# Another order of work in the last group of a fused recurrent and adapter kernel

### Which function is being tuned?

```python
def _L3_cond_ref(x, ada_emb, base_up, base_down, ln_gamma, ln_beta, W1, bias1, W2, bias2):
    ...
    a1, b1, a2, b2 = [t.reshape(B, D, R) for t in jnp.split(w, 4, axis=-1)]
    u = jnp.einsum('btd,bdr->btr', x, a2)
    mid = jnp.einsum('btd,dl->btl', x, base_down) + jnp.einsum('btr,blr->btl', u, b2)
    mid = jax.nn.gelu(mid, approximate=False)
    v = jnp.einsum('blr,btl->btr', b1, mid)
    out = jnp.einsum('btl,kl->btk', mid, base_up) + jnp.einsum('bkr,btr->btk', a1, v)
    return x + out
...
    x = x + _L2_cond_ref(...)      # its result is called x3 in the kernel
    x = x + _L3_cond_ref(x, cond_1024, ...)
```

### Which lines change?

Only what follows the second-last group is changed. TensorE does the k = 0 terms of W_down of both batches of the last group once the first half of x3 is there, and the k = 1 terms behind the rank product u. ScalarE writes the seed of the first batch before the Gelus. TensorE does W_up of the first batch once that batch's Gelu is done, then the rank product v, then W_up of the second batch. ScalarE copies the first batch to y and VectorE the second, and both stores wait until both copies are done.

```diff
-            def store(g):
+            def store(g, last=False):
                 for q in range(GB):
-                    sp.wait_ge(y_done, g * GB + q + 1 + FREE)
+                    sp.wait_ge(y_done, g * GB + (GB if last else q + 1) + FREE)
...
-            for par in range(2):
-                store(GROUPS - 2 + par)
+            store(GROUPS - 2)
+            store(GROUPS - 1, last=True)
...
             outputs(GROUPS - 2, 0)
-            ranks_in(GROUPS - 1)
-            hidden_layer(GROUPS - 1, 1)
-            up_seeds(GROUPS - 1, 1)
-            ranks_out(GROUPS - 1)
-            outputs(GROUPS - 1, 1)
+            last = GROUPS - 1
+            ranks_in(last)
+            up_seed(last, 1, 0, (y_done, last * GB + FREE))
+            hidden_layer(last, 1)
+            up_seed(last, 1, 1, (mid_done, last * GB + GB))
+            ranks_out(last)
+            act.wait_ge(y_stored[0], last * 16 + 1)
+            act.wait_ge(out_pre, last * GB + 1)
+            act.activation(y[:, 0].rearrange("p h t -> p (h t)"), banks[UP[1][0]][:], ACT.Copy).then_inc(y_done, 1)
...
             scan_unit(GROUPS - 1, 1, 1)
+            last = GROUPS - 1
+            dve.wait_ge(y_stored[1], last * 16 + 1)
+            dve.wait_ge(out_pre, last * GB + 2)
+            dve.tensor_copy(y[:, 1].rearrange("p h t -> p (h t)"), banks[UP[1][1]][:]).then_inc(y_done, 1)
...
-            def dense(bank, q, weights, moving, first):
+            def dense(bank, q, weights, moving, first, parts=range(HALVES)):
                 for m in range(HALVES):
-                    for k in range(HALVES):
+                    for k in parts:
...
-            for par in range(2):
-                g = GROUPS - 2 + par
-                down_ranks(g, par)
-                down(g, par, RANK_LOADS * (GROUPS // 2))
-                up_ranks(g, par)
-                up(g, par)
+            down_ranks(GROUPS - 2, 0)
+            down(GROUPS - 2, 0, RANK_LOADS * (GROUPS // 2))
+            up_ranks(GROUPS - 2, 0)
+            up(GROUPS - 2, 0)
+
+            last = GROUPS - 1
+            third = lambda k, q: x3[:, 1, k, q]
+            pe.wait_ge(x3_done, last * 2 + 1)
+            dense(DOWN[1][0], 0, wdown, third, True, (0,))
+            pe.wait_ge(y_done, (last - 1) * GB + 1 + FREE)
+            dense(DOWN[1][1], 1, wdown, third, True, (0,))
+            down_ranks(last, 1)
+            for q in range(GB):
+                dense(DOWN[1][q], q, wdown, third, False, (1,))
+            pe.wait_ge(u_done, last + 1)
+            pe.wait_ge(rank_loaded[1], RANK_LOADS * (GROUPS // 2))
+            ranks(1, DOWN[1], 1, u_s, mid_pre)
+            pe.wait_ge(mid_done, last * GB + 1)
+            pe.wait_ge(up_seeded, last * GB + 1)
+            dense(UP[1][0], 0, wup, lambda k, q: mid[:, q, k], False)
+            up_ranks(last, 1)
+            pe.wait_ge(up_seeded, last * GB + 2)
+            dense(UP[1][1], 1, wup, lambda k, q: mid[:, q, k], False)
+            pe.wait_ge(v_done, last + 1)
+            ranks(1, UP[1], 0, v_s, out_pre)
```

### Where does the old version spend its time?

The page is one execution under the profiler, slowest core; times in us unless marked ns, Lnnn a source line. Parts: engine busy times, 40 slices in busy tenths (PEclk is TensorE's granted clock), DMA queues, the critical chain, the costliest instruction groups (busy, mean ns, idle before and its releaser), DMA issues.

```text
span 956.0 us, 96701 instructions
## 1 busy us (share of the span) xinstructions
PE 903.3 (94%) x42718; PEld 718.7 (75%) x42718; DVE 842.7 (88%) x3138; ACT 595.6 (62%) x2607; POOL 217.5 (23%) x430
## 2 busy tenths in 40 slices
PE   6899999999999999999999997599999999999995
PEld 5799999999999999999999993255555555555554
DVE  3799999999989998999999994999999999999992
ACT  3577777777777777777777772345555554555552
POOL 0011111111111111111111112234333444343340
PEclk9999999999999999999999999889999999999998
DMA  5031331231010010110100101001000000010001
GB/s 182 26 103 48 125 115 55 96 115 36 27 36 27 25 38 25 33 31 27 36 27 27 36 16 25 5 1 50 25 25 25 25 25 25 25 49 25 25 25 44
DMA packets 38005, 41.46 MB, mean 43 GB/s; under 512 B 5088, under 2 KB 31200, under 8 KB 36832
## 3 DMA queue, kind: packets, MB, share of 16 engines
q1 hardware_dynamic: 36832, 40.55, 13.2%
q10 hardware_dynamic: 1152, 0.66, 0.2%
HBM read 32.28 MB, written 8.91 MB: 43 GB/s over the span
## 4 chain that ended last, share of the span: by engine, by line
PE 51%; DVE 34%; issue 9%; ACT 3%; DMA 1%; DVEq 0%; ACTq 0%; SPq 0%
PE bank L776 19%; PE bank L829 17%; PE bank L761 12%; DVE arena L694 11%; DVE early L713 4%; DVE early L704 4%; DVE none_h L625 4%; ACT cand_kept L405 3%; DVE early L717 2%; DVE early L711 2%; DVE early L698 2%; DVE early L692 2%; PE bank L937 1%; PE bank L954 1%; PE bank L908 1%
## 5 line engine op out<-in xcount | busy, mean ns | idle before, releaser
L290 POOL TENSOR_TENSOR x<-x_f,h_f 128x64 f32 x256 | 85.0, 332 | 500.0 <-PE bank L776 498.9
L937 PE MATMUL bank<-x,wl 128*128 (+1 forms) x384 | 182.5, 615 | 0.9 <-DVE rank_rows L671 0.9
L761 PE MATMUL bank<-x_ahead,early 128*32 128x64 f32 x8256 | 171.8, 220 | 4.1 <-ACT bank L363 2.0
L829 PE MATMUL bank<-none_h,early 128*32 128x32 f32 x8192 | 154.2, 199 | 14.7 <-DVE none_h L625 3.4
L776 PE MATMUL bank<-early,none_h 128*32 128x64 f32 x4096 | 165.7, 223 | 0.8 <-issue 0.8
L405 ACT ACTIVATE cand_kept<-bank 128x32 f32<-128x32 f32 x512 | 99.1, 201 | 98.8 <-PE bank L829 98.8
L625 DVE TENSOR_TENSOR_SCAN none_h<-zero_z,cand_kept 128x64 f32<-128x64 f32 x512 | 123.1, 282 | 35.4 <-ACT cand_kept L405 6.7
L829 PEld LDWEIGHTS bank<-none_h,early 128*32 128x32 f32 x8192 | 116.8, 110 | 37.6 <-DVE none_h L625 32.8
L761 PEld LDWEIGHTS bank<-x_ahead,early 128*32 128x32 f32 x8256 | 140.2, 110 | 5.3 <-DMA x_ahead<-in_x 2.8
L937 PEld LDWEIGHTS bank<-x,wl 128*128 128x128 f32 x384 | 69.2, 192 | 89.1 <-issue 89.1
L829 PE MATMUL bank<-rh_f,early 128*32 128x32 f32 x8192 | 130.2, 199 | 1.8 <-issue 1.6
(11 more groups left out here) (105 smaller groups left out, 1608.5 us busy)
## 6 DMA issues: line engine op xcount, KB each, us to landing
x_ahead<-in_x SPq DMA_DIRECT2D x130, 64.0 KB, 1.8
x_in<-in_x SPq DMA_DIRECT2D x32, 256.0 KB, 2.6
arena<-in_w SPq DMA_DIRECT2D x8, 1024.0 KB, 6.3
out<-y SPq DMA_DIRECT2D x32, 256.0 KB, 2.4
rank_rows<-in_bias_rows SPq DMA_DIRECT2D x1, 1024.0 KB, 6.2
arena<-scratch SPq DMA_DIRECT2D x64, 16.0 KB
early<-in_cx SPq DMA_DIRECT2D x1, 768.0 KB, 4.5
early<-in_wx SPq DMA_DIRECT2D x1, 768.0 KB, 6.5
```

Of the source, the lines that this page charges most:

```text
L290: pool.tensor_tensor(x2[:, :, :, s], x1_f[:, u % LOOP], h1_f[:, u % 2], ALU.add).then_inc(x2_done, 1)
L761: mm = pe.matmul(out[32 * j:32 * j + 32], weights(k, j, m), moving(k), start=False, stop=False, tile_position=(0, 32 * j), skip_group_chec ...
L829: mm = pe.matmul(out[32 * j:32 * j + 32], weights(k, j, m), moving(k), start=False, stop=k == 1, tile_position=(0, 32 * j), skip_group_che ...
L937: mm = pe.matmul(banks[(at + 2 * par) % 4][:], wl2[:, k, mat, unit], x2[:, k, bass.ds(p * GB, GB), :].rearrange("p q t -> p (q t)"), start ...
```

### How long did it take before?

| what | value |
|---|---|
| median of 3 runs | 956.68 us (956.67 to 960.65) |
| the profiled execution, its own time | 957.81 us |
| its span | 956.0 us |
| mean granted TensorE clock | 0.987 |
| TensorE matmul busy | 903.3 us, 94% |
| VectorE busy | 842.7 us, 88% |
| ScalarE busy | 595.6 us, 62% |

### Did it help?

New time over old: 0.9964, so close to no change.

| what | before | changed |
|---|---|---|
| median of 22 runs each | 957.71 us (953.90 to 960.65) | 954.94 us (950.54 to 957.38) |
| ratio | | 0.9964, interval 0.9954 to 0.9974 |
| the profiled execution, its own time and span | 957.81 us, 956.0 us | 952.06 us, 950.3 us |
| mean granted TensorE clock | 0.987 | 0.989 |

The change makes the kernel 0.36% faster. That is 3.4 us of 957.71 us, and the interval reaches from 2.5 to 4.4 us. The ratio is not that of the two medians, which differ by 2.77 us; the means of the same runs, 954.50 and 957.98 us, do give 0.9964. The two profiled spans differ by 5.7 us, more than the change is worth, so the last group has to be read from an event that both kernels share, the start of its rank product u, which follows VectorE's last unit of x3 in both.

The account below looks back on a forecast made before the run. The prediction took the last group's chain, where nothing overlaps after VectorE finishes x3 and TensorE and ScalarE take turns, to set the end. It summed 3.1 + 0.5 - 0.1 = 3.5 us to 953.2 us, predicting 953.3 us, range 952.5 to 955.3.

Parts of the forecast that it names:

- The first step: Last group, rank product u to Gelus: half of W_down in TensorE's idle time, the rest at full clock, saves 3.1 us.
- the loss from a fallen clock: Last group: if the clock drops all the same, about 1.3 us of the gain is lost, giving 954.5 us.
- The reason given for the clock to stay up: Before the last rank product u: idle cut to about 1.8 us keeps full speed, since a 1.17 us pause did no harm.
- The second step: Last group, Gelu to W_up: first batch starts behind one Gelu, but the v product joins TensorE's chain; 0.5 us gained.
- The third step: Kernel end: VectorE's parallel copy ends about 0.45 us sooner, but both stores wait for both copies; 0.1 us lost.
- The rival named: Last group: new bursts and pauses keep TensorE at half speed, costing some 9 us, 962.2 us; chance 0.02 for over 0.5% slower.

### Why the prediction held, point by point

The prediction was 953.3 us (its sum gave 953.2), within 0.5% of 956.68 us, by a gain of 3.5 us in three terms. Measured were a ratio of 0.9964 (0.9954 to 0.9974), which is 3.4 us, and medians of 954.94 us beside 957.71 us for the kernel before, in the same series, 2.77 us apart.

The main cause: in the last group every step waits for the one before, and this chain ends the kernel. TensorE stood still for 3.73 us ahead of it, waiting for the second half of x3, and then did the whole of W_down with its clock at half speed at first. The change does the half of W_down that needs only the first half of x3 in that idle time. With this part alone the kernel had a ratio of 0.9960 (0.9947 to 0.9973), and from the rank product u to the Gelus it took 3.66 us instead of 6.76 us; with W_down put back whole into the changed kernel the ratio was 0.9990 (0.9973 to 1.0008) and the stage 8.45 us.

- **The first step, 3.1 us saved between the rank product u and the Gelus: held, 3.11 us in the profiles.** The stage took 3.65 or 3.66 us in all four traces whose kernels keep the early half. It has two pieces. With the early half of W_down done and thrown away, so that only its activity was left, the stage took 5.38 us: the clock gives 1.38 us against the profile of the kernel before. Keeping the work gives the other 1.72 us (5.38 - 3.66).
- **The size of the clock's piece was read from one execution, and it varies.** With W_down whole behind the same pause of 3.73 us, its sixteen matmuls took 4.66 us in one trace and 6.35 us in another, and 6.32 us behind a pause of 3.12 us, where they take 3.72 us at a granted clock of 1.00. Against these traces the clock's piece was 1.4 to 3.1 us, where the prediction put the loss from a fallen clock at 1.3 us, and the whole stage saves 3.1 to 4.8 us. Two of the three traces with the fallen clock lie at the upper end, but the whole time speaks for the lower: with the early half thrown away the ratio was 0.9990 (0.9979 to 1.0000), which is 1.0 us from the clock, between 0.0 and 2.0. The Trainium skill ("TensorE: Matmul & The Clock Gate", "What's actually happening") says that the monitor which sets the clock looks at activity in a rhythm of its own, not started by the kernel, so that the same kernel shows different numbers of slow matmuls; the traces agree that the loss varies (4.66 and 6.35 us behind equal pauses), but none shows the rhythm.
- **The reason given for the clock to stay up was too thin, and the pause it was given for did not come: here the number held in part by luck.** The prediction expected a pause of 1.8 us between the early half and the rank product, and argued that a pause of 1.17 us had done no harm. In the changed kernel's trace the pause was 0.30 us, because the second-last group's W_up ran at half clock and took 5.19 instead of 3.72 us. That happened behind a pause of 1.97 us for the Gelus, so a pause of that length can cost the clock: W_up behind it took 5.2 to 5.4 us in four traces (the changed kernel and three variants) and 3.72 us in two (the kernel before, and the changed kernel with W_down whole). It cost nothing, because VectorE's x3 sets when the last group starts. With that earlier pause filled with matmuls whose result nobody reads, W_up took 3.72 us, the pause ahead of the rank product 1.20 us, and the stage still 3.65 us, in one execution. With the same filling in the kernel before, the pause ahead of the rank product was 3.12 us, the clock fell, and the stage took 8.42 us. A pause of 1.8 us at that very place was not seen in any trace.
- **The second step, 0.5 us from the new order of W_up: held, 0.42 us.** From the start of the Gelus to the end of the last matmul it is 6.20 instead of 6.62 us; the four traces with the new order have 6.19 to 6.21 us, and the four with the old order 6.61 or 6.62 us. W_up of the first batch starts 0.65 us after the Gelus start, instead of 1.83 us, but the rank product v, which had been hidden in that wait, now takes 0.57 us of the chain, and W_up in two bursts takes 3.85 us of it, from start to next start, instead of 3.65 us: 1.18 - 0.57 - 0.20 = 0.41, and the last 0.01 us is rounding. The prediction had left out the cost of the two bursts.
- **The third step, 0.1 us lost at the end: right in direction, 0.2 us measured.** The prediction had the second copy done about 0.45 us sooner with VectorE beside ScalarE; by the traces it was done 0.84 us after the last matmul instead of 1.17 us, 0.33 us sooner. VectorE's copy takes 0.69 us, ScalarE's 0.60 us, and both stores wait for the slower one. The first store was issued 0.87 us after the last matmul, and 0.71 us after it with the copies and waits of before put back, where the last group's end took 4.60 instead of 4.83 us. The last store follows 0.6 us behind the first in either case, so that the second copy's earlier end is worth nothing. This is read from single traces: the whole time of that kernel, a ratio of 0.9976 (0.9966 to 0.9986), can't tell 0.2 us. The Trainium skill ("VectorE: DVE Perf Modes", "Specifications") puts ScalarE nearer to PSUM than VectorE; the trace has ScalarE faster, 0.60 against 0.69 us for the same 128x512 copy out of a bank, but it doesn't show that the placement is the reason.
- **The rival named, a clock at half speed through the whole last group and 962.2 us: did not come.** The granted clock was 1.00 from the rank product u to the last matmul.

What stays open: in the three traces without an early half of W_down, eight matmuls at the start of the tail took 6.2 us, and in the five with the early half, kept or thrown away, they took 4.7 to 5.2 us; the slow W_up of the second-last group also went with the early half, in the four of those five traces that had the pause. Both places lie ahead of anything the change touches. It may be chance in eight single executions; a systematic gain of 1.5 us there on top of 3.3 us would be 4.8 us, more than the 2.5 to 4.4 us of the measured interval. With the early half thrown away it would be 1.5 us on top of 1.4 us, 2.9 us in all, where the whole time gave 1.0 us (0.0 to 2.0). Both speak against a systematic gain and leave its cause, if there is one, open.

### What carries over to other kernels?

Where TensorE waits for the last piece of an operand, split the product by its contraction and do the part whose operand is there: it takes work off the chain (1.7 us here) and keeps the clock up for what follows (1.4 and 3.1 us against two single traces, 1.0 us by the whole time, between 0.0 and 2.0). Two profiles of kernels that differ by less than the spread between executions are compared from a common event near the change, not by their spans. Ahead of two stores that one queue issues one after the other, making the second copy early is worth nothing; what counts is when the first store can be issued.

### What did the runs show of the hardware?

A pause of TensorE of 1.97 to 1.98 us was followed by the loss of the full clock in four of six traces of otherwise equal work ahead of it (sixteen matmuls in 5.2 to 5.4 us instead of 3.72 us); with that pause filled with matmuls it was kept in both traces, and behind the pauses of 1.17 us in four traces and of 1.20 us in one it was not lost. A pause of 3.73 us left the clock at 0.50 for at least 5 us in one trace, while in the kernel before it was back at 1.00 by 942 us, 4 us after the pause. Behind an idle stretch of 9.64 us at the start of the tail, eight matmuls took between 4.65 and 6.22 us in all. This alone accounts for 1.57 of the 5.7 us between the two profiled spans, and it is the only source of the spread between executions that was looked at.
